# Issuing the fills of a DRAM scratch from another queue, and building the level masks from one index pattern

### What does this kernel compute?

```python
x = L0_attn_query                                  # (8, 1024, 128) float32
sa, ca, ga, sb, cb, gb = (silu(c) @ wmod) in six parts     # per batch row
ga, gb = sign(g) * max(|g|, 0.25)
h = layernorm(x) * (1 + ca) + sa
x = x + ga * attn(h)                               # RWKV6 time mixing
h = layernorm(x) * (1 + cb) + sb
x = x + gb * moe(h)                                # 8 experts, top 2, capacity 2560

# attn: xx = shift(h) - h; four low-rank mixes of h + xx*(maa_f + m_f)
#   r, k, v = projections; w = exp(-exp(decay + tanh(xw @ dw1) @ dw2))
#   y_t = r_t (S + u k_t v_t);  S = w_t S + k_t v_t ; group norm; @ W_o
# moe: the rows of x are sent to slots of their two experts, empty slots count
#   as a zero row; h = gelu(x w1 + b1); y = h w2 + b2; weighted sum per token
```

### What does the change do?

The sixteen fill transfers leave ScalarE's program and go to SyncE's, behind its loads of x and ahead of the first expert's weights; SyncE no longer waits for the masks before those weights. GpSimd writes one index pattern instead of seven. VectorE makes the masks of a level with a shift of that pattern and a comparison, in slot 9 of tile 0, after the shifted operands of slot 7 and the statistics of slot 8, and not in slot 5 ahead of them.

```diff
--- before.py
+++ after.py
@@ -227,10 +227,10 @@
         dest = sb("dest", [P, FT, SUB], U32)
         yo = sb("yo", [P, 2, SUB, C])
 
-        def half_block(lv):
-            return (yo[:, 0, :, :].rearrange("p j c -> p (j c)"), yo[:, 1, :, :].rearrange("p j c -> p (j c)"),
-                    w1s[:, 0, :], w1s[:, 1, :], gotT[:, 0, :], gotT[:, 1, :],
-                    scaled[:, :, :].rearrange("p j c -> p (j c)"))[lv].bitcast(I32)
+        place = yo[:, 0, :, :].rearrange("p j c -> p (j c)").bitcast(I32)
+
+        def place_block(lv):
+            return (yo[:, 1, :, :].rearrange("p j c -> p (j c)"), scaled[:, :, :].rearrange("p j c -> p (j c)"))[lv % 2].bitcast(I32)
 
         silu_rep = w2s[:, :, :, :].rearrange("p a f c -> p (a f) c")
         sign, size = yo[:, :, :, :].rearrange("p a j c -> p (a j) c"), gotT[:, :, :].rearrange("p a (b c) -> p (a b) c", c=C)
@@ -329,8 +329,14 @@
                     sp.dma_start(x_all[:, bass.ds((2 * b + p) * SUB, SUB), :],
                                  x_rows[bass.ds(2 * b + p, 1)].rearrange("a p j c -> p (a j) c")).then_inc(x_in[p], 16)
 
+            sp.wait_ge(S["fill_ready"], 1)
+            for e in range(E):
+                sp.dma_start(sent[e * CAP:(e + 1) * CAP, :].rearrange("(p n) r -> p n r", p=P), fill_sent).then_inc(S["filled"], 16)
+                part = TOPK * TOK // E
+                sp.dma_start(back[e * part:(e + 1) * part, :].rearrange("(p m n) r -> p m n r", p=P, n=zero_n),
+                             fill_zero.unsqueeze(1).to_broadcast([P, part // P // zero_n, zero_n, C])).then_inc(S["filled"], 16)
+
             sp.wait_ge(S["rows_mm"], B)
-            sp.wait_ge(S["masks_ready"], 1)
             load_expert(sp, 0, 0)
 
 
@@ -398,9 +404,7 @@
                 g.iota(expert_i[:, :], [[1, E]], base=0, channel_multiplier=0)
                 g.iota(token_i[:, :], [[P, TILES * SUB]], base=0, channel_multiplier=1)
                 g.iota(step_i[:, :], [[0, 1]], base=0, channel_multiplier=1)
-                for lv in range(LEVELS):
-                    h = 1 << lv
-                    g.iota(half_block(lv), [[0, H * SUB], [2, P // 2 // h], [0, h]], base=0, channel_multiplier=0)
+                g.iota(place, [[0, H * SUB], [1, P // 2]], base=0, channel_multiplier=0)
                 g.memset(A[:, :, :, :, :], 0.0)
                 g.memset(R[:, :, :, :], 0.0)
                 g.memset(state[:, :, :, :], 0.0)
@@ -550,14 +554,6 @@
                 if slot_no == 8:
                     act.wait_ge(S["d1_ready"], n + 1)
                     a.activation(d1t[:, :], B7[0:LORA_D, :], ACT.Tanh).then_inc(S["d1t_ready"], 1)
-                if isinstance(n, int) and n == 0 and slot_no == 6:
-
-                    act.wait_ge(S["fill_ready"], 1)
-                    for e in range(E):
-                        act.dma_start(sent[e * CAP:(e + 1) * CAP, :].rearrange("(p n) r -> p n r", p=P), fill_sent).then_inc(S["filled"], 16)
-                        part = TOPK * TOK // E
-                        act.dma_start(back[e * part:(e + 1) * part, :].rearrange("(p m n) r -> p m n r", p=P, n=zero_n),
-                                      fill_zero.unsqueeze(1).to_broadcast([P, part // P // zero_n, zero_n, C])).then_inc(S["filled"], 16)
                 if isinstance(n, int) and n == 1 and slot_no in ROW_SLOTS:
 
                     k = ROW_SLOTS.index(slot_no)
@@ -896,10 +892,12 @@
                     last = v.tensor_scalar(step_block[:, lv:lv + 1], step_i[:, :], lv, None, ALU.logical_shift_right)
                 last.then_inc(S["mask_step"], 1)
                 dve.wait_ge(S["mask_step"], 1)
-                v.tensor_copy(step_block_f[:, :], step_block[:, :]).then_inc(S["mask_step"], 1)
+                v.tensor_scalar(step_block_f[:, :], step_block[:, :], 0.5, None, ALU.mult).then_inc(S["mask_step"], 1)
                 dve.wait_ge(S["mask_step"], 2)
                 for lv in range(LEVELS):
-                    last = v.tensor_scalar(level_mask[:, lv, :], half_block(lv), step_block_f[:, lv:lv + 1], None, ALU.is_equal)
+                    v.tensor_scalar(place_block(lv), place, lv, None, ALU.logical_shift_right).then_inc(S["mask_step"], 1)
+                    dve.wait_ge(S["mask_step"], 3 + lv)
+                    last = v.tensor_scalar(level_mask[:, lv, :], place_block(lv), step_block_f[:, lv:lv + 1], None, ALU.is_equal)
                 last.then_inc(S["masks_ready"], 1)
                 dve.wait_ge(S["masks_ready"], 1)
 
@@ -951,8 +949,6 @@
                     if isinstance(n, int) and n == 0:
                         dve.wait_ge(S["weights_in"], 16 * SMALL_LOADS)
                     v.scalar_tensor_tensor(out=xxx[:, :], in0=xx[:, :], scalar=vecs[:, MAA_X:MAA_X + 1], in1=h, op0=ALU.mult, op1=ALU.add).then_inc(S["xxx_ready"], 1)
-                if isinstance(n, int) and n == 0 and slot_no == 5:
-                    make_masks()
                 if isinstance(n, int) and n == 1 and slot_no == 9:
                     fix_rows()
                 if slot_no == 7:
@@ -962,6 +958,8 @@
                     for f, src in enumerate((B2, B3, B4, B6)):
                         v.scalar_tensor_tensor(out=shifted[:, f, :], in0=src, scalar=vecs[:, MAA_F + f:MAA_F + f + 1], in1=xx[:, :],
                                                op0=ALU.add, op1=ALU.mult).then_inc(S["shift_ready"], 1)
+                if isinstance(n, int) and n == 0 and slot_no == 9:
+                    make_masks()
                 if slot_no == 11:
 
                     dve.wait_ge(S["r_sb"], n + 1)
```

### What does the profiler show before the change?

The page is one execution under the profiler, slowest core; times in us unless marked ns, Lnnn a source line. Parts: engine busy times, 40 slices in busy tenths (PEclk is TensorE's granted clock), DMA queues, the critical chain, the costliest instruction groups (busy, mean ns, idle before and its releaser), DMA issues. The chain is left out here.

```text
span 978.6 us, 16182 instructions
## 1 busy us (share of the span) xinstructions
PE 768.7 (79%) x4639; PEld 573.6 (59%) x4639; DVE 631.1 (64%) x2386; ACT 344.3 (35%) x711; POOL 604.9 (62%) x875
## 2 busy tenths in 40 slices
PE   3367988988898888888898661599999999999600
PEld 1044677765676666666676551377777777777500
DVE  1428999989898898989999653143344334334266
ACT  2033244454345443453444221234334333433200
POOL 6213456887788777887787766155555555555654
PEclk9768999999999999999999755799999999999955
DMA  4992000000000000000000000323322323321089
GB/s 136 358 426 96 1 2 9 18 21 15 18 22 15 20 11 23 14 23 14 17 23 15 23 23 28 93 67 78 94 67 75 100 64 83 87 74 53 29 245 269
DMA packets 75509, 69.69 MB, mean 71 GB/s; under 512 B 8878, under 2 KB 67105, under 8 KB 74418
## 3 DMA queue, kind: packets, MB, share of 16 engines
q1 hardware_dynamic: 54450, 28.48, 10.9%
q10 hardware_dynamic: 11776, 23.40, 6.2%
q0 software_dynamic: 9216, 17.07, 5.4%
HBM read 28.48 MB, written 42.53 MB: 73 GB/s over the span
## 5 line engine op out<-in xcount | busy, mean ns | idle before, releaser
L499 POOL DMA_INDIRECT back<-yo,dest x160 | 156.3, 977 | 59.6 <-issue 59.6
L635 ACT ACTIVATE hid<-bank,b_now 128x512 f32<-128x512 f32 x160 | 109.6, 687 | 178.0 <-PE bank L838 177.3
L846 PEld LDWEIGHTS bank<-w2s,hid 128*128 128x128 f32 x1280 | 149.1, 192 | 18.6 <-issue 18.6
L486 POOL DMA_INDIRECT sent<-pay,slot x128 | 133.6, 1043 | 36.2 <-issue 34.0
L846 PE MATMUL bank<-w2s,hid 128*128 128x128 f32 x1280 | 149.2, 275 | 0.0
L738 PE MATMUL scores<-R,K 128*128 128x128 f32 x896 | 130.9, 294 | 17.9 <-DVE R L989 11.6
L838 PE MATMUL bank<-gotT,w1s 128*128 128x512 f32 x320 | 144.7, 595 | 0.1
L738 PEld LDWEIGHTS scores<-R,K 128*128 128x128 f32 x896 | 117.9, 202 | 44.9 <-DVE R L989 22.5
L1110 DVE TENSOR_TENSOR yo<-bank,b_rep 128x512 f32<-128x512 f32 x40 | 27.7, 692 | 174.8 <-PE bank L846 169.4
L443 POOL TENSOR_TENSOR K<-K,total 128x256 f32<-128x256 f32 x96 | 73.0, 761 | 60.4 <-PE scores L738 60.3
L992 DVE COPY_PREDICATED A<-level_mask,scores 128x512 f32<-128x512 uint8 x112 | 99.2, 885 | 3.5
(11 more groups left out here) (184 smaller groups left out, 1444.5 us busy)
## 6 DMA issues: line engine op xcount, KB each, us to landing
sent<-hid ACTq DMA_DIRECT2D x8, 1320.0 KB, 18.5
got<-sent SPq DMA_DIRECT2D x40, 264.0 KB
back<-hid ACTq DMA_DIRECT2D x8, 1024.0 KB, 19.4
hid<-back SPq DMA_DIRECT2D x32, 256.0 KB, 4.4
x_all<-in_attn_query_dram SPq DMA_DIRECT2D x16, 256.0 KB, 2.8
out_dram<-x_all ACTq DMA_DIRECT2D x16, 256.0 KB, 4.1
back<-yo,dest POOLq DMA_INDIRECT x160
w1s<-in_ffn_w_dram SPq DMA_DIRECT2D x8, 256.0 KB, 2.8
```

The costliest lines, as they stand in the source:

```text
L486: g.indirect_dma_start(out=sent[:, :], out_offset=bass.IndirectOffsetOnAxis(ap=slot[:, q, k:k + 1], axis=0), in_=pay[:, q, k // TOPK, :], ...
L499: g.indirect_dma_start(out=back[:, :], out_offset=bass.IndirectOffsetOnAxis(ap=dest[:, i % FT, j:j + 1], axis=0), in_=yo[:, q, j, :], in_o ...
L635: a.activation(hid[:, i % 2, f, :], bank[f][:, :], ACT.Gelu_apprx_tanh, bias=b1_now[:, half, f:f + 1]).then_inc(S["gelu_ready"], 1)
L846: last = m.matmul(bank[4 + q][:, j * C:(j + 1) * C], hid[:, q, f, j * P:(j + 1) * P], w2s[:, buf, f, :], start=(f == 0), stop=(f == FB - 1))
```

### How fast was the old version?

| What | us |
| --- | --- |
| Median of three runs | 979.62 |
| Span of the profiled execution | 978.6 |
| TensorE, VectorE, GpSimd, ScalarE busy | 768.7, 631.1, 604.9, 344.3 |
| ScalarE busy between 29.4 and 57.9 | 0.0 |
| TensorE busy in the 28.5 between them | 7.1 |
| DMA rate between 36.0 and 75.0 | 422 to 424 GB/s |
| VectorE, statistics of tile 1 | 35.02 to 36.31 |
| GpSimd, seven index patterns | 13.34 to 21.45 |
| First GpSimd scatter's slots ready (late stage of tile 0) | 159.1 |

### Did it help?

New time over old: 0.9752, so faster.

The changed kernel takes 957.46 us, the median of four runs (954.04 to 964.48), against 980.52 us for the kernel before in the same comparison: a ratio of 0.9752, with a 95% interval of 0.9714 to 0.9791. The profiled execution took 960.71 us and its span is 959.0 us, 19.6 us shorter than the span before.

What follows compares the result with a forecast made beforehand. Where the change acts, program order on two engines, VectorE and ScalarE, was taken to bound the kernel, not TensorE or the DMA engines. Of 25.7 us won at the first level, 25.5 came off 979.6, giving 954 us, range 948 to 960.

Steps and rivals of the forecast that it cites:

- ScalarE's program order held the start: Tile 0: ScalarE issues fills until 57.88 us, so TensorE's next tanh starts only at 57.92 and the first level at 62.68.
- The constants and masks ahead of the shifted operands were the second hold: Tile 0: VectorE idles 7.66 us for constants before the masks; shifted operands come at 32.37 us, so TensorE waits 8.19 us.
- The masks set the start after the change, near 37 us: Tile 0 on VectorE: masks take 7.5 us for seven levels, end near 36.2 us; first level starts near 37.
- 25.7 us are won at the start: Tile 0's first level starts near 37 us instead of 62.68, a gain of 25.7 us.
- Nothing later makes up for this: After the start: steps follow one another without slack on VectorE; 25.5 us is taken off the whole time.
- The rival: Tile 0's first levels: saturated DMA holds up code loading or SyncE's later loads; kernel takes 983 us; chance of slower 0.02.

### Why was the prediction right, and which of its steps was wrong?

The time of 957.46 us (981 to 957 in round numbers) lay in the range of 948 to 960 us and 3.5 us above the 954 forecast. Part of that is luck: two errors partly cancel, and the same kernel measured again took 962.88 us against 981.55, above the range. The main cause of the gain was named: ScalarE no longer spends 28.5 us issuing the sixteen fills while TensorE needs its tanh. With the fills moved alone, tile 0's first level started at 41.98 us and not at 62.68, and the kernel took 963.69 us against 981.55. Step by step:

- **ScalarE's program order held the start.** Right. The transfers themselves were no obstacle: they still ran at 416 GB/s from 36 to 75 us after the change, under tile 0's levels, and from the first level to tile 1's start the kernel took 9.3 us and not 12.5.
- **The constants and masks ahead of the shifted operands were the second hold.** Right for the start: with the fills already moved, this part brought the first level from 41.98 to 35.90 us. In the time nothing of it is seen: 963.69 us with the fills moved alone and 962.88 with the whole change, against the same 981.55. Made alone, it let ScalarE begin the fills 7.6 us sooner, at 21.86 and not 29.45; the first level came 6.08 us sooner, and the kernel took 983.34 us.
- **The masks set the start after the change, near 37 us.** Right in kind, 1.1 us too late: they ended at 34.5 and not 36.2, as a shift took 0.42 us and not the estimated 0.6. What TensorE had to do before it, from the product that waits for the shifted operands to the last projection, had been carried over at 7.1 us and took 4.8 at the full clock, but that was not the limit.
- **25.7 us are won at the start.** Mis-sized: it was 26.8 at the first level and 29.9 at tile 1. The other 3.1 us fall between the first level and tile 1, which took 12.5 us before and 9.3 after, and about half of them go with TensorE's clock. Before, the granted clock was 0.50 from 57.9 to 62.7 us, 1.2 GHz, after TensorE had stood idle for 18.26 us, and the eight score products took 2.07 us; after the change it was 1.00 from 0 to 36 us, 2.4 GHz, and they took 1.18. With the fills moved alone the clock was 1.00 there too, and the stretch took 10.8 us. The remaining 1.5 us go with the order of work: the changed kernel's first level waits for the masks until 35.90, and by then TensorE is done with the value products and the first modulation products, which otherwise stand ahead of the second level's.
- **"Nothing later makes up for this": what the start wins, the end keeps.** Wrong, and this is the step that failed. Of a lead of 29.9 us the profiled execution kept 19.6. The seven shifts, one per level, put seven more instructions ahead of VectorE's tile loop, and four times VectorE waits 3.4 to 3.7 us and not 1.2 to 1.9 us for code when the loop returns, 7.7 us more in all. Seven memsets that do nothing useful, put into the kernel before, made the same gaps and cost 6.8 us (990.57 against 983.78). The changed kernel with 76 such memsets, which move the loop to another place, has short gaps and takes 949.63 us (ratio 0.9646 to the kernel before beside it, where the changed kernel has 0.9752 and 0.9823). The two errors, 4.2 us too little at the start and 10.4 us overlooked in the loop, partly cancel. Not all of the 10.4 us are gaps: a second profiled execution of the changed kernel, with gaps of 15.7 us and a mean clock of 0.920 and not 0.912, lost 5.0.

The rival, that saturated DMA engines stretch the start by more than it wins, did not come: tile 1 started 29.9 us earlier.

The mechanism of the long gap is read from single instructions and the code transfers. At the first return of the loop in the changed kernel transfers of code start at about 216.75, 219.25 and 221.5 us, and VectorE begins the iteration 1.8 us after the start of the first. In the kernels with long gaps it then runs three instructions and stands for 2.1 to 2.4 us, until about 1.7 us after the start of the second transfer; this holds for all twenty returns in five traces. In the kernels with short gaps it goes on at once, at all sixteen returns in four traces, and the second transfer comes while it works. That fits a loop whose first three instructions are the last of a piece of code, so that the fourth must wait for the next piece; with seven instructions fewer ahead, ten of the loop lie in the first piece, and they bridge the time. With 76 more ahead, where the edge would lie far behind the head, the third transfer starts only 11 us after the second. The Trainium skill ("Runtime: NRT & Kernel Launch", Instruction fetch mechanics) says that code comes in blocks of 256 instructions (16 KiB), that an engine other than TensorE holds two of them, and that a taken branch to a block it doesn't hold must wait for a fetch. The traces agree with a fetch at each return, 1.2 to 1.9 us at the least, but not with the size: this queue moved 0.36 MB in 44 transfers, 8 KB each, and the measurement decides. The trace names neither the engine nor the place of a transfer, so that the edge lies behind the third instruction is an inference from the stop. That the place of the loop decides is shown.

What stays open is the spread. The changed kernel's eight runs reach from 954.0 to 968.8 us, and within them a lower mean clock goes with a longer time. At equal clock the loop's place is still seen: at 0.919 to 0.921 the changed kernel took 954.0 to 956.2 us, and with 76 more instructions ahead of the loop 949.6 to 951.5 at 0.920. In the profiled execution TensorE stood idle for 3.08 us at 300 us, waiting for ScalarE's normalised rows; then its clock was 0.62 from 305 to 310 us, and eight score products took 1.91 us where they took 1.05 just before. The Trainium skill ("TensorE: Matmul & The Clock Gate", Part 1) says that the activity monitor runs free of the kernel's start, so that the same program meets it differently from run to run; the traces agree in part: in both profiled executions of the changed kernel the clock fell to 0.50 near 172, 238 and 302 us, but near 269 and 382 us only in the first and near 333 us only in the second. With 76 more instructions ahead of the loop the five times lay within 2.5 us of each other, at clocks of 0.920 to 0.922, but with the fills moved alone, also with short gaps, they spread over 6.8 us; what sets the spread was not tried by itself.

### What carries over to other kernels?

- Count an engine's transfers as work of that engine. An issue takes its sequencer's time, above all when the DMA engines are saturated, and belongs on an engine that computes nothing, whenever the data isn't wanted soon.
- A lead won at the start must be followed tile by tile to the end. If it shrinks in a loop that the change doesn't touch, look at the gap where the loop returns; adding a few idle instructions ahead of the loop, in time in which the engine waits anyway, to the unchanged kernel shows whether the place of the code is at fault. The view for it is the single instructions at the head of the loop.
- Fewer operations on an idle engine (GpSimd's seven patterns were 8 us of work off the path by the time slot 9 came) are no gain if they add instructions to the busy one. With the seven patterns kept, the fills moved and the masks late, the kernel took 951.6 us.

### What did the runs show of the hardware?

- Returning to the head of a 327-instruction loop on VectorE costs 1.2 to 1.9 us, or 3.2 to 4.2 us when the loop stands seven instructions later in the program. Over four returns that was 6.2 to 6.5 us against 14.2 to 16.1 us. The difference is one stop of 2.1 to 2.4 us between the loop's third and fourth instruction.
- Two transfers of code at such a return start 2.4 to 2.7 us apart, and each brings 8 KB (0.36 MB in 44).
- Sixteen fills of 1.0 and 1.3 MB cost the issuing engine 28.4 us on ScalarE (29.9 with the masks changed alone) and 27.9 us on SyncE. The first two take 0.4 to 0.7 us, most of the others 1.2 to 1.6, and three of the late ones 2.4 to 5.04.
- A cast of 128 by 128 elements on VectorE took 2.28 us, starting 0.1 us after a GpSimd memset and ending 0.08 us after it, and 0.20 us away from the memsets; a subtraction of two tensors beside such a memset was not slowed (0.69 us, as elsewhere). The Trainium skill ("SBUF — State Buffer", Who interferes with whom) says that a cast in a mode that uses both of VectorE's port pairs and a GpSimd operation exclude each other for a whole instruction; the traces agree for this cast.
